# Layer 1 in two parts of output channels (48 and 16), the second loaded and mixed among the stores of the first, with the rows of the inverse transform as fp32 products on 32-row tiles

## The edit

Layer 1's mixing and inverse transform are done in two parts of output channels, 48 and then 16. The weights of the first part are 17 slices of 768 KB, in a ring of 11 slots with 9 loaded early (7 of 1 MB before); those of the second part come in four groups of four slices (1 MB each) and one last slice, each loaded once enough of the first part is mixed for its place to be free. Mixing of the second part, with its selects, stands among the row products of the first part on TensorE; GpSimd scales its inputs. The high and low split of the columns' result is gone: the 32 non-constant row frequencies are multiplied in fp32, four channels stacked on the four 32-row tiles of TensorE, and the constant frequency goes in by an fp32r product with a broadcast column of an identity. The repeats of y threefold (L790) go with it. Stores stay 32 of 512 KB, each behind its pair's add. The core of the diff:

```diff
+PARTS_OF_C = (48, 16)
+PER_GROUP = 4
...
+    def load(self, eng, r):
+        s = r % self.SLOTS
+        eng.dma_start(self.slots[s], self.dram[r]).then_inc(self.loaded[s], 16)
+    def load_group(self, eng, i):
+        src = self.groups_dram[i] if i < len(self.groups) - 1 else self.last_dram
+        eng.dma_start(self.groups[i], src).then_inc(self.grouped[i], 16)
...
+class PartMix:
...
+    def sync(self, sync):
+        self.spectrum.summed(sync)
+        for r in range(self.weights.early, self.weights.SLOTS):
+            self.weights.load(sync, r)
+        for r in range(self.weights.SLOTS, self.KY):
+            sync.wait_ge(self.mixed, r - self.weights.SLOTS + 1)
+            self.weights.load(sync, r)
+        for i, mixed in enumerate((8, 9, 11, 13)):
+            sync.wait_ge(self.mixed, mixed)
+            self.weights.load_group(sync, i)
+        self.weights.load_group(sync, PER_GROUP)
...
+    def select_all(self, pe, half):
+        if half:
+            pe.wait_ge(self.halved, 1)
+        else:
+            pe.wait_ge(self.low, 2 * self.SETS)
+        for n in range(self.SETS):
+            for l in range(2):
+                for g in self.TURNS[half]:
+                    mm = self.select_group(pe, 1, n, l, g)
+        mm.then_inc(self.turned if half else self.halved, 1)
...
+    def slice(self, pe, part, r):
+        n, at = self.set_of(part, r)
+        co, starts = PARTS_OF_C[part], self.starts(part, r)
+        if starts and part * self.SETS + n >= self.PY:
+            pe.wait_ge(self.low, part * self.SETS + n - self.PY + 1)
+        self.weights.arrived(pe, part, r)
+        pe.wait_ge(self.staged_a, part * self.KY + r + 1)
+        pe.wait_ge((self.staged_d, self.staged_p)[part], len(self.of_b) * (r + 1))
+        for slot in range(0, KSLOTS, PARITIES):
+            for sign in range(SIGNS):
+                for g in range(KX_GROUPS):
+                    kx = KGROUP[g] + slot
+                    modes = [m for m in (kx, kx + 1) if m < KGROUP[g + 1] and sign in signs_of(m)]
+                    if modes:
+                        rows, first = PAIR * (modes[-1] - kx + 1), slot + modes[0] - kx
+                        mm = self.nc.tensor.matmul(self.sums(part, n)[QUADRANT * g:QUADRANT * g + rows, first * co:(first + len(modes)) * co],
+                                                   self.xw[at][:, sign, kx * PAIR:kx * PAIR + rows],
...
+    def gpsimd(self, pool, free):
+        for r in range(self.KY):
+            self.stage_b(pool, self.nc.gpsimd.tensor_scalar, 1, r, self.staged_p)
...
-        for r in range(len(W1_AT), weights.early - 1):
+        for r in range(len(W1_AT), weights.early - 2):
             weights.load(sync, r)
         sync.wait_ge(F.summed, UNITS)
-        weights.load(sync, weights.early - 1)
+        for r in range(weights.early - 2, weights.early):
+            weights.load(sync, r)
...
+def pixels1(nc, d, t, k, x, buffers, late, pick, out_dram, weights, spectrum1, norm1, banks, spec, xw, sets):
+    TWOS = C // 2
+    FIRST = PARTS_OF_C[0] // 2
+    PER_G = 4
+    GBANKS = tuple(c // (2 * PER_G) for c in PARTS_OF_C)
+    EARLY = 4
+    SLICE_AFTER = {m: EARLY + i for i, m in enumerate(m for m in range(FIRST) if m % 4 != 3) if EARLY + i < L1.KY}
+    SELECT_AFTER = {max(SLICE_AFTER) + 1: 0, max(SLICE_AFTER) + 2: 1}
+    KEEP_AFTER = max(SELECT_AFTER)
+    CONSTANT_AFTER = KEEP_AFTER + 2
+    y, constant, dc, g = ([part[n] for part in buffers] for n in range(4))
+    slot_of, before = [], []
+    for m in range(TWOS):
+        open_slots = (2, 1) if m < GROWN else (2, 1, 3) if m < ALL else (2, 1, 3, 0)
+        last = {s: max((i for i in range(m) if slot_of[i] == s), default=-1) for s in open_slots}
+        s = min(open_slots, key=lambda s: last[s])
+        slot_of.append(s)
+        before.append(last[s])
...
+        sync.dma_start(late[:], d["late"]).then_inc(tables_in, 16)
+        for m in range(TWOS):
             sync.wait_ge(added, m + 1)
-            sync.dma_start(out_dram[m], x[:, GCW * m:GCW * (m + 1)]).then_inc(stored, 16)
...
+        def constants(part):
+            if part:
+                mix.wait_kept(pe, part, 0)
+            mix.wait_constant(pe, part)
+            for p in range(PARITIES):
+                mm = nc.tensor.matmul(bank_of(part, 0)[:, p * W:(p + 1) * W], constant[part][:, p * P:(p + 1) * P], k["inv_w"][:],
+                                      start=True, stop=True, skip_group_check=True)
+            mm.then_inc(constant_summed, 1)
+        def columns(part, b):
+            mix.wait_kept(pe, part, min(b, len(mix.PIECES[part]) - 1))
+            if b == 1:
+                pe.wait_ge(constant_done, part + 1)
+            elif b > 1:
+                pe.wait_ge(kept, part * GBANKS[0] + b - 1)
+            for i in range(2):
+                first = (2 * b + i) * SET * DIMS
+                mm = nc.tensor.matmul(bank_of(part, b + 1)[:, i * W:(i + 1) * W], y[part][:, first:first + SET * DIMS], k["inv_w"][:],
                                       start=True, stop=True, skip_group_check=True)
             mm.then_inc(summed, 1)
+        def turn(m, t):
+            part, i = part_of(m)
+            step, kind = divmod(i, 2)
+            for i in range(2):
+                q = slice((2 * kind + i) * DIMS, (2 * kind + i + 1) * DIMS)
+                j = (i + t) % J
+                mm = nc.tensor.matmul(z(m)[:, j, i * W:(i + 1) * W], inv_dims[q, j * P:(j + 1) * P],
+                                      g[part][q, step // 2, step % 2 * W:(step % 2 + 1) * W], start=False, stop=True, skip_group_check=True)
+            return mm
+        def first_turn(m):
+            part, i = part_of(m)
+            step, kind = divmod(i, 2)
+            if before[m] >= 0:
+                pe.wait_ge(added, before[m] + 1)
+            done = part * GBANKS[0] + step // 2 + 1
+            pe.wait_ge(kept, max(done, GBANKS[0] if m >= GROWN else 0, sum(GBANKS) if m >= ALL else 0))
+            pe.wait_ge(constant_done, part + 1)
+            for j in range(J):
+                q = slice((2 * kind + j) * DIMS, (2 * kind + j + 1) * DIMS)
+                nc.tensor.matmul(z(m)[:, j], pick[q, step:step + 1].broadcast_to([DIMS, P]), dc[part][q], start=True, stop=False,
+                                 skip_group_check=True)
+            turn(m, 0).then_inc(turned, 1)
+        def second_turn(m):
+            pe.wait_ge(turned, m + 1)
+            turn(m, 1).then_inc(pixels, 1)
         mix.tensor(pe)
+        mix.slice(pe, 1, 0)
+        mix.select(pe, mix.SETS - 1)
+        mix.slice(pe, 1, 1)
+        constants(0)
+        mix.slice(pe, 1, 2)
+        columns(0, 0)
+        mix.slice(pe, 1, 3)
+        pe.wait_ge(tables_in, 16)
+        pe.wait_ge(picked, 1)
+        mix.wait_kept_d(pe, 0, 1)
+        for m in range(TWOS):
+            first_turn(m)
+            if m > 1 and m != FIRST:
+                second_turn(m - 1)
+            if m in (0, FIRST - 1, TWOS - 1):
+                second_turn(m)
+            if m + 1 < GBANKS[0]:
+                columns(0, m + 1)
+            if m in SLICE_AFTER:
+                mix.slice(pe, 1, SLICE_AFTER[m])
+            if m in SELECT_AFTER:
+                mix.select_all(pe, SELECT_AFTER[m])
+            if m == CONSTANT_AFTER:
+                constants(1)
+            if m == CONSTANT_AFTER + 1:
+                columns(1, 0)
+            if m == CONSTANT_AFTER + 2:
+                columns(1, 1)
     def scalar(act):
+        def low_of(part):
+            act.wait_ge(constant_summed, part + 1)
+            nc.scalar.activation(low[part], bank_of(part, 0), ACT.Copy, scale=k["lo"][:, SPLITS:SPLITS + 1]).then_inc(constant_low, 1)
+        def keep_g(part, b):
+            act.wait_ge(summed, part * GBANKS[0] + b + 1)
+            if b == GBANKS[part] - 1:
+                act.wait_ge(constant_done, part + 1)
+            nc.scalar.activation(g[part][:, b], bank_of(part, b + 1), ACT.Copy).then_inc(kept, 1)
         mix.scalar(act)
+        mix.keep_constant(act, 0)
+        mix.keep_a(act, 0, 0)
+        low_of(0)
+        mix.after_slice(act, L1.KY)
+        keep_g(0, 0)
+        mix.keep_a(act, 0, 1)
+        for r in range(1, EARLY):
+            mix.after_slice(act, L1.KY + r)
+        for m in range(TWOS):
+            if m + 1 < GBANKS[0]:
+                keep_g(0, m + 1)
+            if m in SLICE_AFTER:
+                mix.after_slice(act, L1.KY + SLICE_AFTER[m])
+            if m == KEEP_AFTER:
+                mix.keep_constant(act, 1)
+                mix.keep_a(act, 1, 0)
+            if m == CONSTANT_AFTER:
+                low_of(1)
+                keep_g(1, 0)
+                keep_g(1, 1)
     def gpsimd(pool):
         mix.gpsimd(pool, lambda pool: pool.wait_ge(norm1.sums, 1))
     def vector(dve):
+        def constants_done(part):
+            dve.wait_ge(constant_low, part + 1)
```

(127 more changed lines are left out.)

188 lines of the change are left out of this document (165 added, 23 removed).

## What the kernel has to compute

```python
# x: (8, 256, 256, 64); kernel: (32, 17, 64, 64), complex
def _L1_conv_ref(X, kernel_re, kernel_im):
    kernel = kernel_re + 1j * kernel_im
    Xf = jnp.fft.rfftn(X, axes=(-3, -2), norm='forward')
    Yf = jnp.zeros(Xf.shape[:-1] + (Co,), dtype=Xf.dtype)
    Yf = Yf.at[:, :M0F, :M1].set(jnp.einsum('xyij,bxyj->bxyi', kernel[:M0F, :M1], Xf[:, :M0F, :M1]))
    Yf = Yf.at[:, -M0B:, :M1].set(jnp.einsum('xyij,bxyj->bxyi', kernel[-M0B:, :M1], Xf[:, -M0B:, :M1]))
    return jnp.fft.irfftn(Yf, axes=(-3, -2), s=(s1, s2), norm='forward')
...
x = x + _L0_conv_ref(_gn(x), L0_conv_W_res, L0_conv_b_res, L0_conv_fw0, L0_conv_fw1)
x = x + _L1_conv_ref(_gn(x), L1_conv_kernel_re, L1_conv_kernel_im)
```

## The kernel as it stood

| | before |
|---|---|
| time, median of 3 runs | 350.83 us (350.46 to 351.01) |
| the profiled execution's own time | 352.36 us |
| its span, slowest core | 350.6 us (the others from 342.7 us) |
| TensorE busy | 284.1 us, 81% |
| VectorE busy | 201.2 us, 57% |
| ScalarE busy | 189.5 us, 54% |
| GpSimd busy | 61.2 us, 17% |
| DMA | 86.51 MB, 247 GB/s over the span |

### Profiler output for the unedited kernel

One profiled execution on the slowest core, in us unless ns is written; L12 is line 12 of the kernel. 1 busy time (PEld: TensorE's weight loads), 2 busy tenths in 40 slices (PEclk: granted clock), 3 DMA queues, 4 the chain that ended last, 5 costly groups with the idle time before them and its releaser, 6 DMA issues.

```text
span 350.6 us, 7330 instructions; the slowest of 8 cores (342.7 to 350.6 us)
## 1 busy us (share of the span) xinstructions
PE 284.1 (81%) x2920; PEld 202.4 (58%) x2920; DVE 201.2 (57%) x402; ACT 189.5 (54%) x375; POOL 61.2 (17%) x91
## 2 busy tenths in 40 slices
PE   0959797777676988999999997999976786998780
PEld 0223232457565888999877865633575775665440
DVE  0223343555220695667787878499653224999990
ACT  0856677243110685665578786589542114777730
POOL 0005000110000402222000000000110003799940
PEclk9998999969889898999999999899989698578955
DMA  7999999999996004666666497092499950699996
GB/s 217 323 325 346 340 343 344 343 337 334 334 319 228 4 2 153 206 187 202 199 190 185 139 284 256 23 346 113 136 344 301 323 224 3 245 355 356 351 359 252
DMA packets 16737, 86.51 MB, mean 247 GB/s; under 512 B 1856, under 2 KB 2112, under 8 KB 10432
## 3 DMA queue, kind: packets, MB, share of 16 engines
q1 hardware_dynamic: 16560, 85.21, 73.0%
q10 hardware_dynamic: 144, 0.85, 0.7%
HBM read 69.27 MB, written 16.78 MB: 245 GB/s over the span
## 4 chain that ended last, share of the span: by engine, by line
PE 50%; DMA 19%; DVE 11%; issue 6%; SPq 6%; POOL 4%; ACT 1%; DVEq 0%; ACTq 0%; POOLq 0%
PE k_banks L989 15%; DMA k_x<-in_x 10%; PE k_banks L680 10%; DMA late_ring<-in_w 6%; SPq L489 5%; PE k_banks L884 4%; PE k_banks L1189 3%; PE k_banks L238 3%; DVE p_g L871 3%; DMA p_xt<-in_xt 3%; POOL p_g L1220 3%; PE k_banks L654 2%; PE k_banks L250 2%; PE k_banks L259 2%; PE k_banks L385 2%
## 5 line engine op out<-in xcount | busy, mean ns | idle before, releaser
L989 PE MATMUL k_banks<-once_wscaled,p_xt 128*128 128x128 f32 x512 | 67.6, 285 | 3.6 <-DMA p_xt<-in_xt 2.5
L989 PEld LDWEIGHTS k_banks<-once_wscaled,p_xt 128*128 128x128 f32 x512 | 63.5, 198 | 6.3 <-issue 3.4
L238 PE MATMUL k_banks<-k_x,once_rows_ident 128*64 128x512 f32 x168 | 44.8, 661 | 19.0 <-DMA k_x<-in_x 18.2
L1103 DVE TENSOR_TENSOR k_x<-k_x,k_banks 128x1024 f32<-128x1024 f32 x32 | 39.1, 1220 | 27.4 <-ACT k_banks L1049 27.4
L1049 ACT ACTIVATE k_banks<-k_banks 128x1024 f32<-128x1024 f32 x32 | 32.3, 1010 | 32.6 <-PE k_banks L884 32.6
L540 ACT ACTIVATE first_squares<-k_x 128x1024 bf16<-128x1024 f32 x32 | 33.5, 1048 | 16.4 <-DMA k_x<-in_x 16.4
L1237 DVE TENSOR_TENSOR k_x<-k_x,k_banks 128x1024 f32<-128x1024 f32 x32 | 38.1, 1216 | 2.9 <-PE k_banks L1189 2.5
L680 PE MATMUL k_banks<-w_ring,m_xw 128*32 128x128 f32 (+2 forms) x828 | 34.2, 312 | 6.1 <-issue 3.4
L556 DVE COPY w_rows<-k_banks 128x512 f32<-128x512 f32 x16 | 11.1, 692 | 43.4 <-PE k_banks L238 43.4
L1189 PE MATMUL k_banks<-p_g,k_inv_h 102*128 102x512 f32 x64 | 30.7, 573 | 5.8 <-DVE p_g L1227 3.0
L680 PEld LDWEIGHTS k_banks<-w_ring,m_xw 128*32 128x32 f32 (+1 forms) x828 | 29.9, 129 | 9.4 <-issue 7.7
(11 more groups left out here) (116 smaller groups left out, 374.2 us busy)
## 6 DMA issues: line engine op xcount, KB each, us to landing
w_ring<-in_w SPq DMA_DIRECT2D x26, 1024.0 KB, 13.7
k_x<-in_x SPq DMA_DIRECT2D x16, 1024.0 KB, 29.7
p_xt<-in_xt SPq DMA_DIRECT2D x32, 512.0 KB, 3.8
out<-k_x SPq DMA_DIRECT2D x32, 512.0 KB, 5.5
late_ring<-in_w SPq DMA_DIRECT2D x4, 1024.0 KB, 18.5
m_w<-in_w SPq DMA_DIRECT2D x3, 1024.0 KB, 7.8
w_tables<-in_tables ACTq DMA_DIRECT2D x1, 825.5 KB, 11.4
f_cols<-in_cols_w SPq DMA_DIRECT2D x1, 132.0 KB, 4.2
```

The lines of the kernel that those rows point to most:

```text
L238: mm = self.nc.tensor.matmul(self.pd(n)[RP * a:RP * (a + 1)], self.k["rows_h"][:, j * RP:(j + 1) * RP], src(a, j), start=(j == 0), stop=(j ...
L989: nc.tensor.matmul(by_column[:, :, 2 * i:2 * i + 2], xt[:, slot(n), (i * J + j) * P:(i * J + j + 1) * P], k["wscaled"][:].rearrange("p (o ...
L1103: nc.vector.tensor_tensor(here, here, z[:, n % 2].rearrange("p j (c w) -> p j c w", w=WB), ALU.add).then_inc(added, 1)
```

## A guess before measuring

After a first store at 291 us, TensorE's work was put at 44 us, near 37 us of stores, then VectorE's last eight pairs at 10 us: 345, less a little overlap, plus 2 us for the last store, about 346 us, range 339 to 356.

## Timing with the edit

The edit cost 7.2% of the run time.

The changed kernel takes 377.6 us (377.09 to 378.34, 4 runs) against 350.92 us of the kernel before in the same comparison: a ratio of 1.072, 95% interval 1.066 to 1.077. It is 26.7 us slower where 5 us faster was forecast. Now and then an execution of any kernel is some per cent longer with a lower clock on one die; times and ratios here leave such slow ones out.

A forecast was written before the change was run, and what follows sets the result against it.

The forecast's parts named there:

- the 44 us: New last stage: 24 pairs, 13 second-part slices (0.6 us each), selects (5 us) and columns (2 us), near their stores' 37 us.
- DMA was idle for 14 us and could carry the second part's weights: From 285.5 to 299.6 us, DMA at 0.02: 4.35 MB, about 13 us of transfer, goes into that time and behind it.
- the first store comes 8.5 us sooner: End of the first part: mixed some 10 us sooner, VectorE waiting for the added table, first store at 291 us.
- row tiles overlap: TensorE's last stage: column tiles and row tiles overlap, from a 1.07 us mixing slice and 16 selects in about 0.42 us.
- the sum: Whole end of layer 1: 291 + 44 + 10 is 345, less a little overlap, plus 2 us for the last store.
- The strongest way to the other side: Fp32 products' row tiles do not overlap: a pair over 2.1 us, end about 375 us; slower overall 0.24, no own chance.
- a pair costs 1.15 to 1.3 us: TensorE's row products: four fp32 products of 256 columns and two fp32r picks, overlapped by two, about 1.15 to 1.3 us.
- the second part's selects cost 5 us: TensorE's new last stage: the second part's selects put at 5 us within the 44 us.
- nothing but TensorE's own work spaces the first pairs: Start of the last stage: the 44 us counts pairs, slices, selects and columns, with no term for a wait.
- the last eight pairs take 10 us: End of the kernel: the last eight pairs go at VectorE's 1.22 us each, 10 us.

## Review

### Why the prediction was wrong

The prediction was 346 us, from a first store 8.5 us sooner, 24 pairs among mixing slices and selects in 44 us, and eight more pairs in 10 us. The kernel took 377.6 us. The step that failed is TensorE's work in the new last stage, the 44 us: on the slowest core 63.5 us passed between the end of the first add and that of the 24th. The first store came at 298.6 us and not at 291, the last eight pairs took 9.9 us as put, and 4.1 us came behind them. Two causes inside the stage were measured. The second part's selects were worth 12.3 us (365.3 us without 144 of the 160). TensorE's clock of 1.2 GHz over the narrow products was worth the 6.7 us that 37 added full products gave back (358.6 us), net of their own time. What is left above the kernel before, some 7 us, was tested by no run; the missing gain ahead of the first store, the added products' own time and a mutual wait in the first six pairs lie in it.

- **That DMA was idle for 14 us and could carry the second part's weights: the idleness was there, its use was not.** The second part's weights (17 slices of 256 KB, 4.25 MB and not the 4.35 of the forecast, which changes nothing) went right behind the first part's and had landed by 286.4 us. From 285.0 to 298.6 us DMA stood at 0.03, as before. The stretch was not ended by DMA but by TensorE. (24 stores at the 327 GB/s of before are 38.5 us, not 37; DMA did not bind them either.)
- **That the first store comes 8.5 us sooner: wrong.** It came at 295.3 us in the median of the cores, 295.0 before; on the slowest cores 298.6 and 299.6. TensorE fell behind the weights: between 252 and 300 us it stood 8.4 to 12.4 us, by core, for nothing that the profile shows as a wait, against 5.9 to 7.6 before. The stops fall in the middle of a slice or of a select, where the program has no wait. On the eight cores 34 of them are longer than 0.8 us (22 before). All 34 fall at the same six places in TensorE's order of products, 126 or 127 products apart, and each ends 1.2 to 1.6 us after one 16 KB packet of the instruction queue has landed among the weights' packets (on the slowest core: landed at 264.2, 271.6, 278.0 and 284.6 us, products again at 265.6, 272.9, 279.5 and 286.2). The 22 before do the same, at four of these places. Instructions that arrive late would explain this pattern; no run tested it. After such stops part of the slices ran at 1.2 GHz, in about 1.4 us and not 0.9.
- **That row tiles overlap: right.** A pair of four 256-column fp32 products and two picks took 0.86 us at 2.4 GHz, less than the 1.15 to 1.3 of the sum. The strongest way to the other side, that they do not overlap and the time is 375 us, has nearly the right time and the wrong reason: its nearness is luck.
- **That a pair costs 1.15 to 1.3 us: wrong for the clock it got.** The sum took the rate of products that had run at 2.4 GHz. The pairs are products of 32 rows, and stood at 1.2 GHz for long stretches, where one costs 1.4 to 1.6 us alone and, with a slice, columns and the waits among the first pairs, 3.1 us (7 adds from 298.6 to 320 us on the slowest core). A core of the same execution that had 2.4 GHz over the same pairs shows the price of the clock: it needed 53.3 us between the first add and the 24th. Less their blocks of selects, the two cores needed about 40 and 49 us, where the sum has 39. The runs that moved the clock without lessening the work say the same: with 37 more products over all 128 rows the time fell from 365.3 to 358.6 us with few selects, and from 377.6 to 371.7 us with all of them. With the mixing of 13 slices left out beside the selects it did not fall (365.6 us): all cores then had 1.2 GHz from 300 to 335 us. There the 37 added products gained nothing (ratio 1.039 after 1.041): the slowest core was back at 1.2 GHz by 320 us, while TensorE was busy for 15.00 of the next 15 us.
- **That the second part's selects cost 5 us: wrong by 9, the largest single term of the miss.** The sum scaled from 16 selects in 0.42 us (26 ns each), read where all four row tiles were in use at 2.4 GHz. The second part's selects are made in two halves, each on two of the four tiles. There one takes 45 ns at 2.4 GHz and 87 ns at 1.2 GHz, with 32 or 48 columns instead of 128 or 192. The first part's, over four tiles, take 27 and 46 ns. Either way one tile takes a select every 90 ns at 2.4 GHz and every 173 ns at 1.2 GHz, and the tiles run at once. So the two tiles raised the price from 27 to 45 ns, and the clock from 45 to 87. An estimate from the 46 ns is 7.4 us for the 160, had all four tiles been in use at 1.2 GHz; no run tried it. As it was, with one pair between the halves, they held TensorE from 334.2 to 348.8 us on the slowest core and 13.1 to 14.7 us on all cores. In that block VectorE did one add, where 14.6 us at the 1.6 us that a store took before would be nine. Halving the channels did not halve a select, and splitting the channels in two doubled their number from 160 to 320. Putting successive products on tiles 0 and 2 in turn changed nothing (376.2 us, eight in 0.69 us as before), since the two tiles ran at once already. The Trainium skill, "TensorE: Matmul & The Clock Gate", section "LDWEIGHTS (loading the stationary operand)", gives a load's time by its columns alone, however few the rows: 102 columns would be an estimated 85 ns. The trace agrees in that a select's time does not follow its moving columns, 32 or 144; its step on one tile, 173 ns at 1.2 GHz and 90 ns at 2.4 GHz, is more than the estimate, and what of it is load and what product no run here separates. The same page, section "The mechanism", says that a load overlaps running products when its row group differs. The trace agrees: the second part's loads begin in twos 13 ns apart (334.303 and 334.316 us) and last 0.29 us each.
- **That nothing but TensorE's own work spaces the first pairs: a wait put at nothing.** With two places of output memory for the first six pairs, the products wait for an add that waits for the products before them: 2.31 us a pair at 2.4 GHz, 3.03 us at 1.2 GHz. The first four steps from add to add took 10.5 us on the core at 2.4 GHz and 15.1 us on the slowest, against 5.8 to 6.2 us before, and still 11.1 to 12.4 us in the run at 358.6 us. No run gave these pairs more room.
- **That the last eight pairs take 10 us: right.** From the 24th add to the 32nd it was 9.9 us on the slowest core and 9.8 to 10.8 us on all. Only the end of it went at VectorE's pace (busy for all of 365 to 370 us, DMA at 400 GB/s); the pairs just ahead waited for TensorE, still at 1.2 GHz after the selects.

### What to carry to other kernels

Before work is put into an idle stretch of DMA, ask which engine ends that stretch and the next one, and add up that engine's products one by one. Products whose time does not follow their moving columns (selects, gathers) cost the same for 16 channels as for 64, so a split by channels doubles them. Small products on row tiles run at once, so spread them over all four tiles; on two tiles a select cost 87 ns here and on four 46. A stage of almost only such products stood here at 1.2 GHz while TensorE was busy all the time; cost such a stage at both levels of the clock. When removing work leaves the time where it was, look at the granted clock first.

### What the runs showed that was not expected

- 37 added fp32 products (128 rows, 128 columns, over 192) made the kernel faster, 365.3 to 358.6 us; leaving out most products of 13 slices, at 365.6 against 365.3 us, did not. With both, the added products gained nothing (ratios 1.041 and 1.039).
- A clock of 0.50 with TensorE busy for 15.00 of 15 us, among 32-row products and the few slices' products left.
- In the same execution one core had 2.4 GHz from 300 to 320 us and another 1.2 GHz nearly throughout; VectorE was busy for 16.34 of 20 us on the one and 8.69 of 21.4 us on the other, and they ended at 364.5 and 376.1 us.
- 16 selects (32 rows by 102 columns) over four row tiles take 0.73 us at 1.2 GHz, eight over two tiles 0.69 us, in either order of the program.
- TensorE's stops ahead of the first store come at the same products on all eight cores, 126 or 127 products apart, each 1.2 to 1.6 us behind a 16 KB packet of the instruction queue.
